# A layer norm moved from VectorE to TensorE and ScalarE beside a table gather, and a sorting network moved one stage earlier

## The chip, the cores and the metric

One core of a Trainium2 chip. The metric is the device time of one execution in microseconds (us), as the median of several runs. The core has TensorE (PE; its weight loads are listed as PEld), VectorE (DVE), ScalarE (ACT), GpSimd (POOL) and SyncE (SP), each with a queue of its own, and 16 DMA engines.

## What is computed

A graph network on 100000 nodes of 32 features and 50000 edges: four residual layers, each with a layer norm ahead. The part that matters here is the seam between the first two:

```python
x = x + _L0_gnn_ref(h, edge_index, ...)
h = jnp.maximum(_layernorm(x, axis=-1), 0.0)
x = x + _L1_gnn_ref(h, ...)        # gathers h[row], h[col]
# _L1_gnn_ref:
ef = jnp.concatenate([x[row], x[col]], axis=-1)
h = relu(batch_norm(ef @ W1 + b1, ...)); h = relu(batch_norm(h @ W2 + b2, ...))
out = segment_sum(h, row, num_segments=n)
```

The layer norm is over the 32 features of a row, with 1e-5 under the root.

## The kernel before, in words

The edges are laid out as 128 partitions by 392 columns (`W`); a column block of 8 (`CH`) is a chunk, and there are 49 chunks (`NCH`). The program is a row of stages (`Phase`), each ended by a barrier of all engines, so a stage is as long as its slowest engine. Two stages are touched.

**Gather stage** (`layer01_edges`, phase `l01`, lines 1290 to 1473). POOL issues 8 indirect gathers a chunk, 392 in all, from `agg_tab` into a ring of four buffers (line 1325, by the helper at line 1015); before chunk c it waits until DVE has used chunk c-4. SP brings `xr` and stores the sums `x1`. DVE, per chunk, adds twice (lines 1458, 1459) to have 16 rows of 32 features in each partition, then runs the layer norm in `norm_dve` (lines 895 to 903: sum, mean, centre, square, sum of squares, reciprocal, and maximum with scale), with the square root on ACT (line 908). TensorE turns the normed rows (line 1383), ACT copies them to SBUF (line 1371), TensorE multiplies by the two halves of W1 (lines 1388, 1389), ACT adds the bias into `ZT` (line 1348) and DVE takes batch norm statistics (line 1287). Beside this DVE fills 40 blocks of the node table (line 1397) and works off a generator, `program`, by `sort(n)`, which runs n of its steps: a sorting network of 50176 words (`places`, `Network.steps`) and some index arithmetic (`targets`). Three steps are placed while the square root is awaited and one at the chunk's end.

**The network.** `Network.steps` with one list has 138 compare-exchanges, each a minimum (line 300) and a maximum (line 301) with both inputs in SBUF, and copies, block transposes and sign flips between levels. With its encoding it is 145 steps of the generator; `targets` has 11 more and a last piece.

**Aggregation stage** (`layer1_rest`, phase `l1`, lines 1524 to 1859). Batch norm, the second product, segment sums; POOL scatters 392 columns into the node table (line 1705) and one more row set (line 1709) as they become ready. Then DVE loops over 25 pairs of chunks: a layer norm and edge products that fill rows of `a_tab`. Here a second run of the network (`places`, 4 + 5 steps a pair) is worked off beside it, on the result of the first. SP stores each finished chunk of rows (line 1633) and loads the next (line 1621) once the one before has landed; after all that it stores the network's result and reads it back in another layout (lines 1635, 1637), which the next stage's gathers need as indices (`b_place`).

`retire(g)` clears semaphores of finished stages on POOL (line 131). The node stage far later (lines 2599 to 2720, names `gin_n...`) already has a layer norm by centring matrix, square, averaging matrix, Ln and Exp, with rows turned. Its rows serve as prices.

Of the kernel before, what the change touches and what calls it, by code (L numbers as in the profile page):

```python
# [7 lines left out]
I32 = mybir.dt.int32  # L8
# [1281 lines left out]
def layer01_edges(g, a, A, H, QA, PB, ZT, stats, to):  # L1290
# [3 lines left out]
    with Phase(g, "l01") as ph:  # L1294
        lk, act_in, act_out = ph.sem("lk"), ph.sem("ln_in"), ph.sem("ln_out")
# [3 lines left out]
        t = norm_tiles(ph, N2)  # L1299
        ring = [ph.sb(f"ring{i}", [P, CH, D]) for i in range(NR)]  # L1300
        xr = [ph.sb(f"xr{i}", [P, N2, D]) for i in range(NL)]
        x1, h16, aT = ph.sb2("x1", [P, N2, D]), ph.sb2("h16", [P, N2, D]), ph.sb2("aT", [P, 512])
        psA, psZ = [ph.ps(f"psA{i}") for i in range(2)], [ph.ps(f"psZ{i}") for i in range(2)]
# [41 lines left out]
        def _(act):  # L1345
# [13 lines left out]

            for k in range(NX):  # L1360
                fetch(k)
            for c in range(g.NCH):
                if 1 <= c <= fills:
                    put(c - 1)
                norm_act(g, act, act_in, act_out, c + 1, N2, t)
                if c:
                    out(c - 1)
                act.wait_ge(turned, c + 1)
                if c >= 2:
                    act.wait_ge(done, c - 1)  # L1370
                act.copy(aT[c % 2][:, :], psA[c % 2][:, :]).then_inc(flat, 1)
            out(g.NCH - 1)
# [4 lines left out]
        def _(pe):  # L1377
            for c in range(g.NCH):
                pe.wait_ge(ready, c + 1)
                if c >= 2:  # L1380
                    pe.wait_ge(flat, c - 1)
                for q in range(4):
                    ins = pe.transpose(psA[c % 2][:, q * P:(q + 1) * P], h16[c % 2][:, 4 * q:4 * q + 4, :].rearrange("p t f -> p (t f)"), g.ident[:, :])  # L1383
                ins.then_inc(turned, 1)
                pe.wait_ge(flat, c + 1)
# [4 lines left out]

        @block.vector
        def _(v):
            link = Link(v, lk)

            def fill(k):
                v.wait_ge(xgot2[k % NX], 16 * (k // NX + 1))
                v.tensor_tensor(xin[k % NX][0:q_, :, :], xin[k % NX][0:q_, :, :], over(g.alone[0:q_, :], 1, BN), ALU.add).then_inc(xmade, 1)

            def places():
# [4 lines left out]
                net.encode(v, link, g.num_b[:, :].unsqueeze(1), line[:, :, :], 1, 25087.5, 16)  # L1404
# [40 lines left out]
            program = itertools.chain(places(), targets())  # L1445
# [5 lines left out]
            for c in range(g.NCH):  # L1451
# [4 lines left out]
                if c >= 2:  # L1456
                    v.wait_ge(xkept[c % 2], 16 * (c // 2))
                link.inc(v.tensor_tensor(x1c[:, 0:CH, :], xr[c % NL][:, 0:CH, :], H[:, cols, :], ALU.add))
                link(v.tensor_tensor(x1c[:, CH:N2, :], xr[c % NL][:, CH:N2, :], ring[c % NR][:, :, :], ALU.add))
                v.sem_inc(used, 1)  # L1460
                if c >= 2:
                    v.wait_ge(turned, c - 1)
                norm_dve(v, link, act_in, act_out, c + 1, x1c[:, :, :], N2, t, h16[c % 2][:, :, :], lambda: sort(3)).then_inc(ready, 1)
# [5 lines left out]
                sort(1)  # L1469
# [54 lines left out]
def layer1_rest(g, A, B, Z, ZT, QA, PB, stats, inv, rows_b):  # L1524
# [5 lines left out]
    with Phase(g, "l1") as ph:  # L1530
# [29 lines left out]
        placed, lkept = ph.sem("placed"), ph.sem("lkept")  # L1560
        net = Network(ph, g, 1, False, True)
        place = net.C[0][0:SR, :, :].rearrange("p q r -> p (q r)").bitcast(I32).unsqueeze(1)
# [47 lines left out]
        def _(sp):  # L1610
# [11 lines left out]

            sp.wait_ge(spread, 1)
# [92 lines left out]
        def _(v):  # L1716
# [67 lines left out]
            def places():  # L1784

# [1377 lines left out]
```

## Time and profile before

| | |
|---|---|
| three runs | 5980.67, 5981.77, 5991.99 us; median 5981.77 |
| profiled execution | 5995.4 us, of it 5993.6 us span from first to last instruction |
| busy share of the span | DVE 74%, POOL 74%, PE 37%, ACT 27% |
| gather stage | about 1602 to 2142 us |
| aggregation stage | about 2142 to 2751 us |
| granted TensorE clock | 0.773 of full over the span; 0.50 through the gather stage |

The stages follow one another without overlap. A view taken over the whole span mixes stages with different limits; it has to be read by windows of time.

### The profile page before, as it was taken

To read this page: it belongs to the slowest core of one execution; us is meant where nothing else is said; L and a number is where in the kernel's file an instruction comes from. 1 tells how busy PE (TensorE), PEld (TensorE's weight loads), DVE (VectorE), ACT (ScalarE), POOL (GpSimd) and SP (SyncE) were. 2 spreads that over 40 slices of the span, in tenths; PEclk is the share of its full clock that TensorE was granted. 3 is DMA by queue.
4 is the path that set the end of the run, shared out by engine and by line. 5 is a ranking of instruction groups with operands and counts; after the bars stand their busy time and mean duration, and the time that the engine had idled before them with its cause. 6 is when DMAs were issued, how large, how long until landed. Compare 5 with 4: busy or idle time off the path is not lost. (4 is left out here: it accounts for less than half of the span.)

```text
span 5993.6 us, 39982 instructions
## 1 busy us (share of the span) xinstructions
PE 2201.3 (37%) x7947; PEld 1448.7 (24%) x7947; DVE 4423.0 (74%) x8572; ACT 1588.4 (27%) x2988; POOL 4412.4 (74%) x4331
## 2 busy tenths in 40 slices
PE   0000000000622351003666777533357767775221
PEld 0000000000511120002444566433334334343110
DVE  9999997899488779997998788666756756664110
ACT  0000000222411130112332333355545545553000
POOL 7777777777777747775776777577767767775777
PEclk9999999999855565556887788655579988986555
DMA  2111111111388731234443344477757757784110
GB/s 46 29 31 36 29 27 31 25 26 25 90 121 121 105 76 39 67 91 129 108 111 95 55 63 66 69 100 99 99 76 83 92 74 82 87 85 80 48 48 19
DMA packets 641274, 417.04 MB, mean 70 GB/s; under 512 B 358465, under 2 KB 591764, under 8 KB 640263
## 3 DMA queue, kind: packets, MB, share of 16 engines
q0 software_dynamic: 138736, 87.60, 23.7%
q1 hardware_dynamic: 481724, 292.72, 16.7%
q10 hardware_dynamic: 20570, 34.17, 1.6%
q14 instruction: 177, 1.45, 0.1%
q8 instruction: 67, 1.10, 0.1%
HBM read 229.23 MB, written 187.55 MB: 70 GB/s over the span
## 5 line engine op out<-in xcount | busy, mean ns | idle before, releaser
L1015 POOL DMA_INDIRECT gin_ring<-tab,QB x784 | 792.7, 1011 | 242.9 <-issue 238.1
L1015 POOL DMA_INDIRECT c_ring<-tab,QB x784 | 779.1, 994 | 243.5 <-issue 238.4
L2015 PE MATMUL c_psU<-spline,c_hzT 97*128 97x288 f32 x1568 | 559.0, 506 | 228.5 <-DVE c_V L1970 221.1
L1705 POOL DMA_INDIRECT nodes<-H,a_out x392 | 410.3, 1047 | 162.0 <-issue 119.2
L1015 POOL DMA_INDIRECT sort_ring<-xe_tab,b_place x392 | 424.3, 1082 | 122.7 <-issue 119.2
L1015 POOL DMA_INDIRECT c_ring<-a_tab,b_place x392 | 394.7, 1007 | 154.3 <-issue 105.4
L1015 POOL DMA_INDIRECT sort_ring<-in_x_dram,sort_raw x392 | 416.2, 1062 | 119.9 <-issue 119.2
L1015 POOL DMA_INDIRECT l_ring<-agg_tab,QA x392 | 406.1, 1036 | 119.3 <-issue 119.3
L2938 POOL DMA_INDIRECT out_dram<-out_rowr,b_out x392 | 387.8, 989 | 140.9 <-issue 119.2
L1015 POOL DMA_INDIRECT l_ring<-in_x_dram,a_own x376 | 370.7, 986 | 118.7 <-issue 114.3
L2015 PEld LDWEIGHTS c_psU<-spline,c_hzT 97*128 97x128 f32 x1568 | 345.2, 235 | 361.3 <-issue 196.9
L1970 DVE TENSOR_TENSOR c_V<-c_psU,W 128x576 f32<-128x576 f32 x392 | 287.5, 754 | 105.1 <-PE c_psU L2015 70.6
L3007 DVE TENSOR_TENSOR out_rowr<-out_y,out_xin 128x256 f32<-128x256 f32 x49 | 20.8, 425 | 382.6 <-DMA out_dram<-out_rowr,b_out 382.4
L1976 DVE TENSOR_REDUCE c_T<-c_V 128x64 f32<-128x576 f32 x392 | 283.5, 744 | 0.0
L2204 PE MATMUL c_psD<-root,c_aT 128*128 128x128 f32 x784 | 155.9, 362 | 321.6 <-ACT c_aT L2194 321.6
L2204 PEld LDWEIGHTS c_psD<-root,c_aT 128*128 128x128 f32 x784 | 140.4, 263 | 346.7 <-ACT c_aT L2194 341.9
L2025 ACT COPY c_hzT<-c_psT 96x512 f32<-96x512 f32 x196 | 112.1, 581 | 338.4 <-PE c_psT L2002 337.6
L300 DVE TENSOR_TENSOR sort_x<-sort_x 98x512 f32<-98x512 f32 (+1 forms) x315 | 189.4, 601 | 10.8
L301 DVE TENSOR_TENSOR sort_x<-sort_x 98x512 f32<-98x512 f32 (+1 forms) x315 | 189.3, 601 | 10.8
L1383 PE MATMUL l_psA<-ident,l_h 128*128 128x128 f32 x196 | 54.7, 435 | 353.0 <-DVE l_h L903 353.0
L2002 PE MATMUL c_psT<-ident,c_hz 128*96 128x128 f32 x784 | 155.6, 350 | 69.3 <-DVE c_hz L1962 68.6
L243 PE MATMUL sort_w_psc<-sort_w_w2c,sort_w_rb1w 64*128 64x32 f32 x2 | 0.6, 408 | 489.9 <-DVE sort_w_rb1w L236 489.9
(607 smaller groups left out, 7759.9 us busy)
## 6 DMA issues: line engine op xcount, KB each, us to landing
a_tab<-l_rows SPq DMA_DIRECT2D x49, 468.0 KB, 3.1
tab<-c_rows SPq DMA_DIRECT2D x147, 128.0 KB, 2.1
x_lin<-c_ring SPq DMA_DIRECT2D x49, 256.0 KB, 3.2
c_din<-dst_lin SPq DMA_DIRECT2D x98, 128.0 KB, 2.9
c_ring<-tab SPq DMA_DIRECT2D x98, 128.0 KB, 3.1
c_ring<-tab,QB POOLq DMA_INDIRECT x784, 3.5
dst_lin<-c_yd SPq DMA_DIRECT2D x98, 128.0 KB, 3.2
c_xin<-x_lin SPq DMA_DIRECT2D x98, 128.0 KB, 4.6
```

Of the source, the lines that this page charges most:

```text
L300: link(v.tensor_tensor(lo, x, y, ALU.min))
L301: link(v.tensor_tensor(hi, x, y, ALU.max))
L1015: pool.indirect_dma_start(out=ring[:, at + j, :], out_offset=None, in_=table, in_offset=bass.IndirectOffsetOnAxis(ap=idx[:, w:w + 1], axis ...
L1383: ins = pe.transpose(psA[c % 2][:, q * P:(q + 1) * P], h16[c % 2][:, 4 * q:4 * q + 4, :].rearrange("p t f -> p (t f)"), g.ident[:, :])
L1705: pool.indirect_dma_start(out=g.nodes2, out_offset=bass.IndirectOffsetOnAxis(ap=A.out[:, w:w + 1], axis=0), in_=Z[:, w, :], in_offset=None ...
L1970: v.tensor_tensor(self.V[n % 3][:, :, :, :], self.psU[i % 2][:, :, 0:288].rearrange("p t (o j) -> p t o j", j=9), over(self.W01[:, at:at + ...
L1976: v.tensor_reduce(self.seg.into(c)[:, 2 * i:2 * i + 2, :], self.V[n % 3][:, :, :, :], AX.X, ALU.add).then_inc(self.added, 1)
L2002: ins = pe.transpose(self.psT[n % self.nT][0:3 * D, t * P:(t + 1) * P], self.hz[c % 2][:, 4 * u + t, :, :].rearrange("p k f -> p (k f)"), ...
L2015: ins = pe.matmul(self.psU[i % 2][:, t, 0:288], self.hzT[c % 2][:, (2 * i + t) * P:(2 * i + t + 1) * P], w[:, :, :].rearrange("p o j -> p ...
L2025: act.copy(self.hzT[c % 2][0:3 * D, u * 512:(u + 1) * 512], self.psT[n % self.nT][0:3 * D, :]).then_inc(self.flat, 1)
L2204: ins = pe.matmul(o[:, q * P:(q + 1) * P], self.aT[c % 2][:, q * P:(q + 1) * P], w[:, :], start=bias is None, stop=bias is None, skip_grou ...
L2938: pool.indirect_dma_start(out=out, out_offset=bass.IndirectOffsetOnAxis(ap=B.out[:, w:w + 1], axis=0), in_=rowr[c % NB][:, j, :], in_offse ...
```

## The change

Three things. (1) In the gather stage the layer norm no longer runs on DVE. The summed rows are turned by TensorE as they are (`turn`), ACT copies them out, TensorE centres them by a matrix (`centre`), ACT squares, TensorE averages (`average`), ACT takes Ln and then Exp with factor -0.5, and DVE does one pass, maximum and product, from PSUM into `aT` (`scale`), after which TensorE multiplies by W1 (`multiply`). The chain of chunk c-1 is finished while chunk c goes through its first half. (2) The second network run moves from the aggregation stage to the gather stage: the generator there is now network, network, `targets`, at 4 and then 2 or 3 steps a chunk. Its store and load back are the first DMAs that SP issues after the pair loads. (3) The constant row of the node fill is read from PSUM, and semaphores are also retired at the start of the gather stage.

```diff
-        t = norm_tiles(ph, N2)
+        xT, square, inverse = (ph.sb(n, [P, 512]) for n in ("xT", "square", "inverse"))
+        psA, psV, psL = ph.ps("psA"), ph.ps("psV"), ph.ps("psL")
+        psC, psZ = [ph.ps(f"psC{i}") for i in range(2)], [ph.ps(f"psZ{i}") for i in range(2)]
...
             pool.iota(line[:, 0, :], [[1, SF]], base=0, channel_multiplier=SF).then_inc(numbered, 1)
+            retire(g)
...
+            act.preload_act_table_set("natural_log_exp_and_others")
...
-            for c in range(g.NCH):
+            for c in range(g.NCH + 1):
                 if 1 <= c <= fills:
                     put(c - 1)
-                norm_act(g, act, act_in, act_out, c + 1, N2, t)
+                if c < g.NCH:
+                    act.wait_ge(turned, c + 1)
+                    act.copy(xT[:, :], psA[:, :]).then_inc(flat, 1)
+                if c:
+                    act.wait_ge(averaged, c)
+                    act.activation(inverse[:, :], psV[:, :], ACT.Ln, bias=g.eps[:, :]).then_inc(inverted, 1)
+                    act.wait_ge(inverted, 2 * c - 1)
+                    act.activation(inverse[:, :], inverse[:, :], ACT.Exp, scale=-0.5).then_inc(inverted, 1)
+                if c < g.NCH:
+                    act.wait_ge(centred, c + 1)
+                    act.activation(square[:, :], psC[c % 2][:, :], ACT.Square).then_inc(squared, 1)
                 if c:
                     out(c - 1)
...
+            turn(0)
+            centre(0)
+            for c in range(1, g.NCH):
+                turn(c)
+                average(c - 1)
+                centre(c)
+                multiply(c - 1)
+            average(g.NCH - 1)
+            multiply(g.NCH - 1)
...
+            link(v.tensor_copy(psL[:, 0:D], g.alone[:, :]))
-                v.tensor_tensor(xin[k % NX][0:q_, :, :], xin[k % NX][0:q_, :, :], over(g.alone[0:q_, :], 1, BN), ALU.add).then_inc(xmade, 1)
+                v.tensor_tensor(xin[k % NX][0:q_, :, :], xin[k % NX][0:q_, :, :], over(psL[0:q_, 0:D], 1, BN), ALU.add).then_inc(xmade, 1)
...
+            def scale(c):
+                v.wait_ge(inverted, 2 * (c + 1))
+                if c >= 2:
+                    v.wait_ge(done, c - 1)
+                v.scalar_tensor_tensor(aT[c % 2][:, :], psC[c % 2][:, :], 0.0, inverse[:, :], ALU.max, ALU.mult).then_inc(scaled, 1)
+
+            program = itertools.chain(places(line[:, :, :]), places(g.slot_a[:, :].unsqueeze(1)), targets())
...
                 v.sem_inc(used, 1)
-                norm_dve(v, link, act_in, act_out, c + 1, x1c[:, :, :], N2, t, h16[c % 2][:, :, :], lambda: sort(3)).then_inc(ready, 1)
+                v.sem_inc(ready, 1)
+                sort(4)
+                if c:
+                    scale(c - 1)
                 if c >= 2:
                     v.wait_ge(zkept, c - 1)
                     link.inc(stats_of(g, v, stats, ZT, c - 2, c - 2))
                 if c < fills:
                     fill(c)
-                sort(1)
+                sort(2 + c % 2)
+            scale(g.NCH - 1)
...
+            sp.dma_start(g.place_lin.rearrange("(p f) -> p f", f=SF), g.num_b[:, :]).then_inc(lkept, 16)
+            sp.wait_ge(lkept, 16)
+            sp.dma_start(B.place[:, :], g.place_lin.rearrange("(p w) -> p w", w=W)).then_inc(lkept, 16)
             sp.wait_ge(spread, 1)
...
-            sp.wait_ge(placed, 1)
-            sp.dma_start(g.place_lin.rearrange("(p f) -> p f", f=SF), place[:, 0, :]).then_inc(lkept, 16)
-            sp.wait_ge(lkept, 16)
-            sp.dma_start(B.place[:, :], g.place_lin.rearrange("(p w) -> p w", w=W)).then_inc(lkept, 16)
...
                 centre(j)
-                sort(4)
                 if j:
                     v.wait_ge(lk, link.n)
                     scale(j - 1)
-                sort(5)
                 variance(j)
...
-            sort(None)
```

## Rows read from the trace of the kernel before

**Rows 1.** Busy time by stretch: us, each engine's busy time and count, clock, DMA.
```profile
1602.00:2142.00 540.00, 156.22 (x392) 92.37 (x392) 421.75 (x875) 62.81 (x148) 406.62 (x393) 0.50 0.76 108
2411.00:2681.00 270.00, 0.00 (x0) 0.00 (x0) 249.59 (x709) 33.16 (x127) 208.41 (x203) 0.50 0.28 78
```

**Rows 2.** Groups by line, gather stage: count, busy us, mean ns, idle before and releaser.
```profile
L1015 POOL DMA_INDIRECT l_ring<-agg_tab,QA x392 | 406.1, 1036 | 119.3 <-issue 119.3
...
L897 DVE TENSOR_TENSOR l_ln_xc<-l_x,l_ln_s 128x512 f32<-128x512 f32 x49 | 34.0, 693 | 1.7
...
L1458 DVE TENSOR_TENSOR l_x<-l_xr,H 128x256 f32<-128x256 f32 x49 | 20.8, 425 | 86.9 <-DMA l_ring<-agg_tab,QA 82.3 <-issue 3.2 <-DVE a_out L1424 0.7
...
L908 ACT ACT_TABLE_LOAD x1 | 1.3, 1283 | 5.7 <-issue 5.7
```

**Rows 3.** Timeline inside one chunk of the gather stage: start us, us, engine, line.
```profile
1804.49 0.69 DVE L897 TENSOR_TENSOR l_ln_xc<-l_x,l_ln_s 128x512 f32<-128x512 f32 x1
1804.54 1.46 POOL L1015 DMA_INDIRECT l_ring<-agg_tab,QA  x1 [0.30 <-issue]
...
1805.95 0.69 DVE L899 TENSOR_REDUCE l_ln_var<-l_ln_sq 128x16 f32<-128x512 f32 x1
1806.31 0.94 POOL L1015 DMA_INDIRECT l_ring<-agg_tab,QA  x1 [0.31 <-issue]
```

**Rows 4.** The page's costliest groups: indirect gathers of other stages.
```profile
L1015 POOL DMA_INDIRECT gin_ring<-tab,QB x784 | 792.7, 1011 | 242.9 <-issue 238.1
...
L1015 POOL DMA_INDIRECT sort_ring<-xe_tab,b_place x392 | 424.3, 1082 | 122.7 <-issue 119.2
```

**Rows 5.** Groups by line, aggregation stage from 2411 to 2681 us.
```profile
L1705 POOL DMA_INDIRECT nodes<-H,a_out x203 | 209.8, 1034 | 61.9 <-issue 61.9
L301 DVE TENSOR_TENSOR l_x<-l_x 98x256 f32<-98x256 f32 x108 | 45.9, 425 | 3.7
```

**Rows 6.** Node stage, groups by line: Ln, the scaling from PSUM, Exp.
```profile
L2656 ACT ACTIVATE gin_nroot<-gin_nps,eps 128x512 f32<-128x512 f32 x94 | 64.6, 687 | 47.8 <-PE gin_nps L2609 47.8
...
L2692 DVE SCALAR_TENSOR_TENSOR gin_nhT<-gin_nps,gin_ninv 128x512 f32<-128x512 f32 x94 | 60.5, 686 | 118.5 <-ACT gin_ninv L2659 118.3
...
L2659 ACT ACTIVATE gin_ninv<-gin_nroot 128x512 f32<-128x512 f32 x94 | 53.5, 619 | 0.0
```

**Rows 7.** Timeline: start of the aggregation stage, ACT, then PE at the lower clock.
```profile
2146.11 0.29 ACT L1499 ACTIVATE l_bn_sd<-l_bn_var,eps 128x1 f32<-128x1 f32 x1 [4.78 <-DVE l_bn_var L1511]
...
2148.14 3.78 PE L1584 MATMUL l_psM<-ZT,w 128*128 128x512 f32 x4 [2.25 <-ACT ZT L1648]
```

**Rows 8.** Timeline: last chunk of the gather stage.
```profile
2131.57 0.43 DVE L1458 TENSOR_TENSOR l_x<-l_xr,H 128x256 f32<-128x256 f32 x1 [4.95 <-DMA l_ring<-agg_tab,QA]
...
2141.43 0.43 DVE L1287 BATCH_NORM_STATS2 stats<-ZT 128x6 f32<-128x254 f32 x1 [3.87 <-ACT ZT L1348]
```

**Rows 9.** Instructions of line 131: duration ns min, median, max; first and last start.
```profile
L131 POOLq DRAIN  x3: 118/770/15463, 2142.4 to 3795.9; - x3
L131 POOLq EVENT_SEMAPHORE_RANGE_CLEAR  x3: 246/286/632, 2143.2 to 3796.0; - x3
```

**Rows 10.** Timeline: SP's stores of rows once the network has run out, first and last.
```profile
2685.65 0.53 SPq L1633 DMA_DIRECT2D a_tab<-l_rows  x1
...
2741.46 0.51 SPq L1633 DMA_DIRECT2D a_tab<-l_rows  x1
```

**Rows 11.** Timeline: end of the aggregation stage and the next stage's first gather.
```profile
2715.56 0.98 POOL L1709 DMA_INDIRECT nodes<-l_ends,a_put  x1 [0.30 <-issue]
...
2747.98 0.33 SPq L1637 DMA_DIRECT2D b_place<-place_lin  x1
...
2751.66 0.98 POOL L1015 DMA_INDIRECT c_ring<-a_tab,b_place  x1 [35.12 <-POOLq L99]
```

**Rows 12.** Timeline: another stage's end, closed by POOL, and the next gather.
```profile
3286.51 1.62 POOL L1925 DMA_INDIRECT tab<-c_ends,b_put  x1 [20.98 <-DMA tab<-c_rows]
...
3290.72 0.99 POOL L1015 DMA_INDIRECT c_ring<-tab,QB  x1 [2.59 <-POOLq L99]
```

More of the change, by code:

```diff
@@ L1294, in layer01_edges @@
     with Phase(g, "l01") as ph:
-        lk, act_in, act_out = ph.sem("lk"), ph.sem("ln_in"), ph.sem("ln_out")
+        lk = ph.sem("lk")
+        centred, squared, averaged, inverted, scaled = (ph.sem("ln_" + n) for n in ("centred", "squared", "averaged", "inverted", "scaled"))
         got, xgot = [ph.sem(f"got{i}") for i in range(NR)], [ph.sem(f"xgot{i}") for i in range(NL)]
@@ L1377, in _, with turn, average, centre @@
         def _(pe):
-            for c in range(g.NCH):
+            def turn(c):
                 pe.wait_ge(ready, c + 1)
-                if c >= 2:
[L1381 to L1385, printed above, removed]
+                for q in range(4):
+                    ins = pe.transpose(psA[:, q * P:(q + 1) * P], x1[c % 2][:, 4 * q:4 * q + 4, :].rearrange("p t f -> p (t f)"), g.ident[:, :])
+                ins.then_inc(turned, 1)
+            def average(c):
+                pe.wait_ge(squared, c + 1)
+                pe.matmul(psV[:, :], g.mean[:, :], square[:, :], start=True, stop=True).then_inc(averaged, 1)
+            def centre(c):
+                pe.wait_ge(flat, c + 1)
+                if c >= 2:
+                    pe.wait_ge(scaled, c - 1)
+                pe.matmul(psC[c % 2][:, :], g.center[:, :], xT[:, :], start=True, stop=True).then_inc(centred, 1)
+            def multiply(c):
+                pe.wait_ge(scaled, c + 1)
                 if c >= 2:
@@ L1403, in places @@
                 net.top(v, link)
-                net.encode(v, link, g.num_b[:, :].unsqueeze(1), line[:, :, :], 1, 25087.5, 16)
+                net.encode(v, link, g.num_b[:, :].unsqueeze(1), payload, 1, 25087.5, 16)
                 yield
@@ L1559, in layer1_rest @@
         many, at, aside = ph.sb("many", [P, 1]), ph.sb("at", [P, 1]), ph.sb("aside", [P, 1], I32)
-        placed, lkept = ph.sem("placed"), ph.sem("lkept")
-        net = Network(ph, g, 1, False, True)
-        place = net.C[0][0:SR, :, :].rearrange("p q r -> p (q r)").bitcast(I32).unsqueeze(1)
+        lkept = ph.sem("lkept")
         block = ph.block()
@@ L1782, in seams @@
                 link(v.tensor_tensor(B.put[:, :], at[:, :], many[:, :], ALU.add))
-            def places():
-                word = lambda: net.X[0][0:SR, 0:1, :].bitcast(I32)
-                net.top(v, link)
-                net.encode(v, link, g.num_b[:, :].unsqueeze(1), g.slot_a[:, :].unsqueeze(1), 1, 25087.5, 16)
-                yield
-                yield from net.steps(v, link, 1, False)
-                link(v.tensor_scalar(place[:, :, :], word(), 65535, None, ALU.bitwise_and))
-                v.sem_inc(placed, 1)
-            program = places()
-            def sort(n):
-                for _ in itertools.islice(program, n):
-                    pass
             def fill():
```

14 lines of the change are left out of this document (3 added, 11 removed).

## The prediction

> **What bounds the kernel now.** The chain of waits followed back from the end covers the last stage alone, so it says nothing here. I went by the busy time in windows, then by the groups of each window, then by the timeline at the two stage ends. Since every stage ends in a barrier, each of the two is summed by itself, and the differences add.
>
> The *gather stage* lasts 540 us with DVE busy for 421.75 and POOL for 406.62 [rows 1]. DVE looks like the bound, but it isn't: ahead of its first add it waits 82.3 us in all for gathers, while POOL's idle time is issue alone, 119.3 us in 392 instructions [rows 2]. POOL never waits for a ring buffer. The stage is 392 x (1.036 + 0.304) = 525 us of gathers, with a head and a tail. So work taken from DVE is worth nothing by itself here. What can pay is the length of one gather. Undisturbed it takes 0.94 us, the mean is 1.036, so 38 us of the stage are excess. The timeline shows where it arises: the gather at 1804.54 begins while DVE runs line 897, which has two inputs in SBUF, and takes 1.46; the one at 1806.31 begins beside line 899, with one input, and takes 0.94 [rows 3]. I read this as: a gather that begins in a DVE pass with two SBUF inputs waits for that pass to end.
>
> The *aggregation stage* is two chains from 2411 us on. POOL's last scatter (line 1709) starts at 2715.56; the next stage's first gather starts only at 2751.66, and POOL waits 35.12 us of that time [rows 11]. What it waits for is DVE's pair loop with the network in it (249.59 us busy of 270 until 2681, [rows 1]), then the last pairs, the last row store at 2741.46 [rows 10], and then the place table's store and load back (line 1637 at 2747.98, [rows 11]). Here DVE and the SP tail are the bound, and POOL is next: a stage end that POOL closes takes 4.2 us from such a scatter to the next gather [rows 12], so it is 36.1 - 4.2 = 32 us behind.
>
> **The change in the aggregation stage.** The network leaves. It is 276 minimum and maximum passes of 0.425 us [rows 5] at a pitch of about 0.46 with the gap to the next, so 127 us, and 47 other passes; I put it at 155 us of DVE time. Without it the loop is as fast as it was once the network had run out: 16 stores from 2685.65 to 2741.46, 3.72 us a chunk, SP's load and store round trips being the limit [rows 10]. 49 x 3.72 = 182 us, with some 10 us for the first pair: the loop ends near 2411 + 192 = 2603. So of the 155 us only what lies above POOL's chain counts. The store and load back of the places go to SP's queue ahead of its wait for the segment sums; they need one round trip each (3.7 us from the landing side of line 1637 to the barrier's end [rows 11]), in a stretch where SP has its pair loads behind it and waits for DVE. Queued behind them are the first three row loads, needed only after 2411. I cost them at nothing; if that cover were gone they would cost 7 us on a loop that has 100 us to spare.
>
> POOL now closes the stage. Its scatters get shorter too, since they no longer meet the network: the 203 of this window take 1.034 us against 0.98 for the last ones [rows 5, 11]. Some of that excess belongs to the loop's own passes, so I take 0.044 x 203 = 9 us (bounds 0 and 11). Line 1709 then starts at 2715.56 - 9 = 2706.6. With the 4.2 us of a stage end, the next stage starts at 2710.8 instead of 2751.66: **41 us** gained, bounds 32 and 43.
>
> One thing is added at the start of this stage: ACT's table for Sqrt isn't loaded any more when it begins. In the gather stage the load (1.283 us) was issued ahead of the first wait [rows 2]; here ACT is idle 4.78 us before line 1499 [rows 7], so I cost it at 0, and at 1.3 if it came behind the wait. The Trainium skill (ScalarE: Activation LUTs, What ACT_TABLE_LOAD costs) puts a switch to a different set at about 2.66 us with its drain and says that the load stands right before the activation that needs it. Going by that page the sum would be 2.7 us less of a gain if the wait came first, and the row of line 908 shows that it need not.
>
> **The change in the gather stage.** *DVE's load.* Out go five passes of 128x512 a chunk (lines 895, 897, 898, 899, 903, each like the 0.693 of line 897, [rows 2]), and some 0.45 us of small ones: 3.9 us a chunk. In come one pass from PSUM of 0.686 [rows 6] and the second network. A chunk now has the adds (0.9 us), 6.5 steps of 155/145 = 1.07 us (7.0), the scaling (0.65), statistics (0.35) and the fill (0.75): 9.6 us. The 302 steps of both networks with `targets` fit in the 318 that 49 chunks offer, so nothing is left for the end. A chunk of gathers is 8 x 1.34 = 10.7.
>
> *The new wait.* DVE waits in `scale` for the inverse root of the chunk before. From `ready`: four transposes 1.15 us; the averaging product, which at the lower clock occupies PE for 1.7 and is readable after about 2.1 (two products of 512 columns, four passes, take 3.78 us at the clock of this stretch, [rows 7]); Ln 0.687 and Exp 0.619 [rows 6]: 4.7 us with the hops. DVE arrives after four steps, 3.7 to 4.4 us. It waits up to 1.0 us, on average some 0.6. Behind it on DVE stand statistics, fill and the next adds, and for the adds POOL waits, four buffers later. 9.6 + 0.6 = 10.2 us a chunk is still under the gathers, and the ring carries single chunks over. PE has 7.2 us a chunk (transposes 1.15, two products 1.7, W1 2.3), ACT about 4. So POOL stays the bound.
>
> *The gathers.* Two-input passes a chunk before: two adds of 0.42, three norm passes of 0.69, the fill 0.81, 4 steps of the network (8 x 0.42). If gathers began at random, one would wait the sum of half the squares over the chunk's length: (0.36 + 1.44 + 0.66 + 1.4)/2/10.7 = 0.18 us; the row says 0.096, a factor of 0.53. After: two adds and 13 exchange passes, (0.36 + 2.3)/2/10.4 = 0.128, times 0.53 is 0.068. The scaling and the fill drop out, one input being in PSUM. A gather would take 1.01 us, and the stage 392 x 0.026 = **10 us** less. Bounds: 1.082, in the stage where DVE does hardly anything but a larger network, is 18 us more; 0.94 without any excess is 38 less, and excluded by 240 us of exchange passes left; 1.011, the node stage [rows 4], is what I arrive at. I keep -20 to +18.
>
> *Ends.* `retire` now stands before the first gather: drain and clear, 0.12 to 0.77 and 0.25 to 0.63 us (the 15.5 is a drain behind gathers) [rows 9]; 1.2 us lost. The last chunk's chain is longer. Before, from the adds done (2132.3) to the last statistics (2141.9) 9.5 us [rows 8]. After: turn 1.15, average of chunk 47 1.7, centre 1.7, W1 of chunk 47 which waits for its scaling at 5.4 and then takes 2, average 2.1, Ln and Exp 1.35, scaling 0.7, W1 2.1 (as many columns as one product of 512), bias and statistics 1.0: 14.8 at the lower clock. **5 us** lost, 2 if the clock is full.
>
> **Sum** against the profiled execution: 5995.4 - 41 - 10 + 5 + 1 = 5950. Its distance to the median of the runs, 13.6 us, is kept: 5981.8 - 45 = 5937 us.
>
> **Rivals.** (a) *The exchanges hurt as much as the norm did.* Gathers go to 1.05 or more instead of 1.01, +5 to +18 us in the gather stage, total 5952 to 5965. For it: 57% of DVE's time is now in two-input passes, and 1.082 exists. Against: each such pass is 0.42 long where the norm's were 0.69. (b) *DVE becomes the bound of the gather stage*, slower than before: `scale` waits for a chain through three engines, and if the inverse came 7 us after `ready` and not 4.7, a chunk would take DVE 12.5, the ring would run dry and POOL would wait for `used`. It decides against POOL from 10.5 us a chunk; the whole kernel is slower than before from 525 + 35 = 560 us, that is 11.9 a chunk; at 12.5 it is 47 x 1.8 = 85 us longer, total 6020. Against: every piece of the chain has a row. A mild form, 11.2 a chunk, gives 5970. (c) *The aggregation stage doesn't shed its tail*: something other than POOL holds it, for instance ACT or the stores at higher DMA load; each 10 us of it is 10 us. At the loop's rate of 3.72 it would have to be 60% slower. Half the gain lost: 5958. (d) *Both gains are larger*: gathers at 0.985 and no excess left in the scatters, 5925.
>
> **How the numbers follow.** The forecast, 5928 to 5947, 0.62; (a) 0.14; (d) 0.10; (c) 0.05; (b) 0.09, of which 0.02 still faster, 0.03 within 0.2% of before and 0.04 slower. The range reaches from (d)'s 5920 to the end of (a), 5963. A difference under 0.2%, 12 us, can't be told from none by this measurement. Faster by more than that 0.93, same 0.03, slower 0.04.
>
> **What would show it.** The place table's load before 2411 us, line 1709 followed by the next stage's first gather within 5 us, and row stores 3.7 us apart: then the aggregation step is right. In the gather stage: POOL's idle time issue alone and a mean near 1.01 with DVE still waiting for gathers, or else POOL waiting on DVE's `used`, which is (b). DVE's idle time before the scaling shows whether the chain takes 4.7. It is wrong if the two-input reading is wrong, since then the gathers stay at 1.036 or go anywhere.

## The result and the profile after

The changed kernel takes **5935.18 us** (median of 4 runs, 5934.39 to 5940.3) against 5981.22 us for the kernel before on the same chip (4 runs): ratio 0.9921, 95% interval 0.9908 to 0.9933, so 46 us or 0.8% faster. The profiled execution took 5934.39 us with a span of 5932.3.

First the busy time by stretch (columns as in [rows 1]); the first line is the gather stage, the other two are the row loop of the aggregation stage and what comes after it.

```profile
1602.00:2133.00 531.00, 275.22 (x588) 128.44 (x588) 413.68 (x908) 146.40 (x247) 394.63 (x394) 0.65 0.70 109
2402.00:2600.00 198.00, 0.00 (x0) 0.00 (x0) 152.89 (x579) 52.12 (x197) 152.25 (x151) 0.50 0.53 159
2600.00:2703.00 103.00, 0.30 (x1) 0.30 (x2) 0.31 (x2) 0.00 (x0) 77.09 (x79) 0.50 0.05 10
```

DVE is as busy in the gather stage as before (413.68 against 421.75 us): the second network took the room that the norm left. PE's granted clock there is 0.65 where it was 0.50. In the aggregation stage DVE has stopped before 2600, while POOL goes on for 100 us more.

The groups by line of the gather stage (columns as in [rows 2]):

```profile
L1015 POOL DMA_INDIRECT l_ring<-agg_tab,QA x392 | 393.9, 1005 | 120.6 <-issue 120.6
L301 DVE TENSOR_TENSOR l_x<-l_x 98x256 f32<-98x256 f32 x216 | 92.0, 426 | 7.4
...
L1479 DVE SCALAR_TENSOR_TENSOR l_aT<-l_psC,l_inverse 128x512 f32<-128x512 f32 x49 | 33.9, 692 | 27.1 <-ACT l_inverse L1376 26.2
...
L1495 DVE TENSOR_TENSOR l_x<-l_xr,H 128x256 f32<-128x256 f32 x49 | 20.9, 426 | 55.1 <-DMA l_ring<-agg_tab,QA 54.4
```

A gather takes 1.005 us instead of 1.036, POOL's idle time is still issue alone, DVE still waits for gathers (54.4 us, before 82.3), and for the inverse it waits 26.2 us in all. The new layer norm, with its chain through three engines, did not make DVE the bound.

The two stage ends, from the timeline (start, duration, engine, line):

```profile
2120.31 0.42 DVE L1496 TENSOR_TENSOR l_x<-l_xr,l_ring 128x256 f32<-128x256 f32 x1
...
2126.89 1.02 PE L1395 MATMUL l_psV<-l_square,mean 128*128 128x512 f32 x2
...
2131.82 0.42 DVE L1287 BATCH_NORM_STATS2 stats<-ZT 128x6 f32<-128x254 f32 x1 [1.47 <-ACT ZT L1351]
...
2132.82 1.28 ACT L1538 ACT_TABLE_LOAD   x1 [1.09 <-PEq L99]
...
2136.50 0.29 ACT L1538 ACTIVATE l_bn_sd<-l_bn_var,eps 128x1 f32<-128x1 f32 x1 [2.40 <-DVE l_bn_var L1550]
...
2270.53 0.33 SPq L1662 DMA_DIRECT2D b_place<-place_lin  x1
...
2582.98 2.38 SPq L1673 DMA_DIRECT2D a_tab<-l_rows  x3
...
2699.89 0.98 POOL L1745 DMA_INDIRECT nodes<-l_ends,a_put  x1 [0.30 <-issue]
...
2702.42 0.23 DVE L2135 COPY c_whole<-b_pfx 128x128 f32<-128x128 f32 x1 [118.94 <-PEq L99]
2703.05 0.98 POOL L1015 DMA_INDIRECT c_ring<-a_tab,b_place  x1 [2.18 <-POOLq L99]
```

From the last scatter to the next stage's first gather it is 3.16 us, where it was 36.1 ([rows 11]), and DVE had been waiting for 118.94 us: POOL closes the stage. The place table is loaded by 2271, long before. The stores of rows follow each other every 3.7 us (3.68 from 2424.6 to 2575.5), as forecast. ACT's table load has ended 2.4 us before its activation starts.

Where the time went, in one table. All values but the totals are worked out from the first and last starts that the tile's view gives for the three indirect groups, as in these rows of the changed kernel (duration min/median/max in ns, first and last start in us):

```profile
L1015 POOL DMA_INDIRECT l_ring<-agg_tab,QA x392: 940/947/1463, 1604.9 to 2117.1; - x196
L1015 POOL DMA_INDIRECT c_ring<-a_tab,b_place x392: 940/944/1714, 2703.1 to 3215.3; - x196
L1741 POOL DMA_INDIRECT nodes<-H,a_out x392: 982/983/1717, 2175.8 to 2698.6; - x196
```

"Gathers" is from the first to the last start of the first row (part of G); "G" from the first gather to the first scatter (the gather stage with the head of the next); "A" from the first scatter to the next stage's first gather. "Total" is the median of the runs, each beside the kernel before of its own set.

| kernel | gathers | G | A | G+A | total | before |
|---|---|---|---|---|---|---|
| before | 524.3 | 581.3 | 566.0 | 1147.3 | | 5981.2 |
| after | 512.2 | 570.9 | 527.3 | 1098.2 | 5935.2 | 5981.2 |
| network alone (e1) | 597.0 | 677.7 | 525.7 | 1203.4 | 6050.6 | 5988.7 |
| norm alone (e2) | 504.9 | 563.8 | 565.2 | 1129.0 | 5972.7 | 5988.7 |
| e2 + passes, two SBUF inputs (e3) | 511.1 | 570.1 | 564.1 | 1134.2 | 5967.9, one run | 5988.7 |
| e2 + passes, one PSUM input (e4) | 502.8 | 567.0 | 564.4 | 1131.4 | 5972.3, one run | 5988.7 |
| after, second set | 511.7 | 571.8 | 527.0 | 1098.8 | 5934.2 | 5981.4 |
| fill from SBUF (e5) | 515.9 | 574.6 | 527.3 | 1101.9 | 5942.0 | 5981.4 |
| slack used (e6) | 510.3 | 569.3 | 533.1 | 1102.4 | 5942.0 | 5981.4 |
| broadcasts in PSUM (e9) | 510.9 | 570.2 | 521.9 | 1092.1 | 5930.1 | 5981.4 |
| after, third set | 510.3 | 569.2 | 527.1 | 1096.3 | 5933.7 | 5983.2 |
| scaling early (e7) | 540.2 | 617.3 | 527.8 | 1145.1 | 5980.9 | 5983.2 |
| scaling late (e11) | 510.4 | 571.9 | 529.1 | 1101.0 | 5937.0 | 5983.2 |
| product in PSUM (e10) | 512.9 | 572.7 | 521.6 | 1094.3 | 5935.2 | 5983.2 |

G+A fell by 49.1 us; the medians fell by 46.0, 47.2 and 49.5 in the three sets. So these two stages hold all of it. The three profiles of the changed kernel differ by 1.9 us in "gathers", 2.6 in G and 0.3 in A: that is the noise against which a single profile is to be read. The profiled execution of before was 61 us longer than that of after; the other 12 us lie in later stages whose code is the same. One of them, with 784 gathers from `tab`, took 1052.5 us from its first to its last gather before, and between 1038.8 and 1050.6 in the thirteen other profiles.

### The profile page after: what moved, and what is told of

Its sections match the earlier page's. It is cut to its first block and busy times, and to the rows that moved or that the text cites. A ratio compares the mean times of both kernels' runs of the same rounds, so it can differ in the third digit from the quotient of the medians.

```text
span 5932.3 us, 40170 instructions
## 1 busy us (share of the span) xinstructions
PE 2323.1 (39%) x8143; PEld 1486.2 (25%) x8143; DVE 4272.1 (72%) x8279; ACT 1674.4 (28%) x3087; POOL 4384.8 (74%) x4331
## 3 DMA queue, kind: packets, MB, share of 16 engines
q8 instruction: 69, 1.13, 0.1%
## 5 line engine op out<-in xcount | busy, mean ns | idle before, releaser
L1015 POOL DMA_INDIRECT l_ring<-agg_tab,QA x392 | 393.9, 1005 | 120.6 <-issue 120.6
```

Of the source, the lines that this page charges most:

```text
L1015: pool.indirect_dma_start(out=ring[:, at + j, :], out_offset=None, in_=table, in_offset=bass.IndirectOffsetOnAxis(ap=idx[:, w:w + 1], axis ...
```

## The experiments

**Is the change two gains, or one that needs the other?** e1 takes the network's move alone, e2 the norm's alone.

e1, against the kernel before (with the edits of the diff in `layer1_rest`):
```diff
-            program = itertools.chain(places(), targets())
+            program = itertools.chain(places(line[:, :, :]), places(g.slot_a[:, :].unsqueeze(1)), targets())
...
-                norm_dve(..., lambda: sort(3)).then_inc(ready, 1)
+                norm_dve(..., lambda: sort(4)).then_inc(ready, 1)
...
-                sort(1)
+                sort(2 + c % 2)
```


> Only the second network moves to the gather stage (6 to 7 steps a chunk); the layer norm stays whole on DVE. Theory (DVE had to be relieved first): a chunk of DVE in the gather stage was 421.75 / 49 = 8.6 us busy plus about 0.7 us of idle time that is not the wait for gathers; with 3.2 us more of the network it is about 12.6 us, over the 10.7 us of 8 gathers, so that POOL comes to wait for the release of a ring buffer, the stage takes about 49 x 12.6 = 617 us instead of 524 (+93) and the aggregation stage gives back 39: total about 6030 us (6000 to 6050). Rival (the move is worth its 39 us wherever the norm is, DVE's waits take up the network): about 5943 us, gathers following each other without a wait.

Measured: 6050.62 us, ratio 1.0109 (1.0093 to 1.0124), 62 us *slower*. Groups by line, POOL, in the stretch of the stage:

```profile
L1015 POOL DMA_INDIRECT l_ring<-agg_tab,QA x392 | 412.6, 1053 | 185.6 <-issue 109.6 <-DVEq L1460 76.0
```

POOL now waits 76.0 us for `used`. G is 96 us longer and A 40 shorter (expected 39). The 93 us expected for the stage were forecast from the first to the last gather, and there it is 73; the other 24 come behind the last gather, where DVE still has its last chunks to do. Together that is +56 us where +54 was expected; the total, +62 in its set, ended 0.6 us above the range. The rival is out.

e2, against the changed kernel (`layer1_rest` as before the change):
```diff
-            program = itertools.chain(places(line[:, :, :]), places(g.slot_a[:, :].unsqueeze(1)), targets())
+            program = itertools.chain(places(line[:, :, :]), targets())
...
-                sort(2 + c % 2)
```


> Only the layer norm moves to TensorE and ScalarE; the second network stays in the aggregation stage. Theory (a gather is lengthened by the DVE passes with two SBUF inputs that it meets): with some 155 us of such passes fewer than in the changed kernel the gathers take about 0.975 us instead of 1.005 and the stage about 500 us from the first to the last gather, 24 less than before the change; less 1.3 for the earlier retire and 2 for the longer tail that makes about -21 us: about 5960 us. The aggregation stage is as before the change (609 us from its start to the next stage's first gather, scatters about 1.045 us). Rival (what lengthens a gather is something else, the DMA traffic of the stage for one, and the change's 12 us come only from the norm's products): gathers stay at 1.005, 5970 us.

Measured: 5972.72 us, ratio 0.9976 (0.9967 to 0.9985), 16 us faster. Gathers take 0.986 us (expected 0.975, the changed kernel 1.005); "gathers" is 19.4 us shorter than before (expected 24); A is unchanged within 0.8 us. So the second network does lengthen the gathers, by 5 to 7 us against the three profiles of the changed kernel, but by less than I forecast. The total alone would not have told: 16 us lie between the 21 of the theory and the 12 of the rival. It is the 0.986 that speaks against the rival's 1.005.

Alone +62 and -16 us, together -46: the network's move pays only because the norm has left DVE. The 39 us of A come in e1 too; they are a gain only as long as DVE's chunk in the gather stage stays under POOL's.

**What lengthens a gather?** e3 and e4 add the same five passes a chunk to e2 and differ in one operand (`spare` is 392 columns of PSUM):
```diff
+                for _ in range(5):
+                    link(v.tensor_tensor(spare, A.pfx[:, :], A.last[:, :], ALU.max))   # e3
+                    link(v.tensor_tensor(spare, spare, A.last[:, :], ALU.max))         # e4
```


> As e2, with five extra DVE passes a chunk that compute nothing of the result: maximum of two 128x392 tiles, both read from SBUF, written to PSUM, some 0.58 us each, 142 us in the stage. Theory (a gather that begins during a pass with two SBUF inputs waits for its end): 2.9 of 10.3 us are such a pass, mean rest 0.29 us, so +0.08 us a gather, about 1.05 us, and the stage about 30 us longer than in e2 (20 to 35). Rival (only DVE being busy or its writes matter): the same lengthening here and in e4.

> As e3, but one of the two inputs of the five extra passes is read from PSUM; length, number, order and output are the same. Theory: gathers and stage as in e2, within 3 us. Rival (DVE's busy time lengthens the gathers): as in e3.

Groups by line of the gather stage, e3 and then e4:

```profile
L1015 POOL DMA_INDIRECT l_ring<-agg_tab,QA x392 | 392.9, 1002 | 120.6 <-issue 120.6
...
L1510 DVE TENSOR_TENSOR l_psL<-a_pfx,a_last 128x392 f32<-128x392 f32 x245 | 140.6, 574 | 6.7
```
```profile
L1015 POOL DMA_INDIRECT l_ring<-agg_tab,QA x392 | 384.5, 981 | 120.7 <-issue 120.7
...
L1510 DVE TENSOR_TENSOR l_psL<-l_psL,a_last 128x392 f32<-128x392 f32 x245 | 140.2, 572 | 6.7
```

The same number of passes of the same length: 8.3 us between e3 and e4 in "gathers", while e4 is 2.1 us below e2. In e4, 79 gathers began in such a pass with more than 0.16 us of it left, and none of them took over 0.96. DVE's busy time costs a gather nothing; the second SBUF input does. (In G only 3.1 us lie between e3 and e4, and e4 lies 3.2 us above e2: with the passes DVE had only 19.3 us of waiting for gathers left and ended later. The single total of e3 lies below that of e4; by the spread of totals, below, it says nothing.) In the profiles of e2 and e4 the shortest gather took 0.943 us, in the others 0.938 to 0.940. Counted above the shortest gather of each run, the excess of all 392 is 17.0 us in e2, 24.4 in e3 and 14.9 in e4, so that the passes of e3 cost 7.5 us by this count. The direction is as expected, the size is not: 6.2 to 7.5 us over e2 where I had put 30. The timeline of the changed kernel says why:

```profile
1627.85 0.42 DVE L300 TENSOR_TENSOR l_x<-l_x 98x256 f32<-98x256 f32 x1
1628.19 0.94 POOL L1015 DMA_INDIRECT l_ring<-agg_tab,QA  x1 [0.30 <-issue]
...
1647.33 0.43 DVE L300 TENSOR_TENSOR l_x<-l_x 98x256 f32<-98x256 f32 x1
1647.40 1.18 POOL L1015 DMA_INDIRECT l_ring<-agg_tab,QA  x1 [0.30 <-issue]
...
1717.91 0.42 DVE L300 TENSOR_TENSOR l_x<-l_x 98x256 f32<-98x256 f32 x1
1718.12 1.03 POOL L1015 DMA_INDIRECT l_ring<-agg_tab,QA  x1 [0.30 <-issue]
```

With R us of the pass left, the gather takes R + 0.82, and never less than 0.94: R = 0.36 gives 1.18, R = 0.21 gives 1.03, R = 0.08 nothing. So the first 0.13 us of waiting are free, and a short pass costs far less than its length. In the gather stages of all fourteen profiles, 2776 gathers began more than 0.045 us into an exchange, an add, a norm pass, a fill from SBUF or an extra pass of e3, all with two SBUF inputs, and 2773 of them took what this sum says, to 0.02 us. Of the 143 that began within the pass's first 0.045 us, 137 were not held.

The Trainium skill (SBUF — State Buffer, SBUF: two separate sides) says that DVE and GpSimd share a port pair, that a DVE operation in a 2-port mode, or one with two SBUF inputs against a GpSimd operation that reads SBUF, locks it, and that the later of the two blocks until the first is done. The rows agree for a gather that begins in the pass. They don't bear out that the whole rest of the pass is lost. Nor do they show the other direction: more than 200 of the 245 passes of e3 began while a gather was running, and the passes took 0.574 us, against 0.572 in e4.

Two SBUF inputs are not the only case. Passes of the kinds TENSOR_SCALAR and COPY, with one input and their output in SBUF, hold a gather too: of 132 gathers in the fourteen profiles that began in one with more than 0.16 us left, 121 took R + 0.82. In the changed kernel ten gathers lost 1.4 us to them. Reductions, transposes and batch norm statistics, also with one input in SBUF, held none of the 313 gathers that began in one. Below, R is 0.21 and the gather takes 1.03.

```profile
1657.88 0.29 DVE L357 TENSOR_SCALAR l_x<-l_x 98x256 f32<-98x256 f32 x1
1657.96 1.03 POOL L1015 DMA_INDIRECT l_ring<-agg_tab,QA  x1 [0.30 <-issue]
```

By that law and starts at random, one every 1.3 us, a pass of length L costs (L - 0.13)^2 / 2.6: 245 passes of 0.574 us would be 18.6 us. Measured were 6.2 to 8.3. The starts are not at random, because the hold itself sets the next one. A held gather ends 0.82 us after the pass, and the next begins 0.30 us later, at R + 1.12. The passes of e3 begin 0.608 us apart, so that two more have ended at R + 1.22: the next gather has 0.10 us left, which is free. Here are the five passes of one chunk, merged into one line, and the three gathers that begin in them:

```profile
1688.48 3.00 DVE L1510 TENSOR_TENSOR l_psL<-a_pfx,a_last 128x392 f32<-128x392 f32 x5
1688.55 1.31 POOL L1015 DMA_INDIRECT l_ring<-agg_tab,QA  x1 [0.30 <-issue]
...
1690.16 0.95 POOL L1015 DMA_INDIRECT l_ring<-agg_tab,QA  x1 [0.30 <-issue]
1691.41 0.95 POOL L1015 DMA_INDIRECT l_ring<-agg_tab,QA  x1 [0.30 <-issue]
```

Of the 49 trains of five passes, 39 held one gather, ten held none and no train held two; that makes 9.3 us in all. The exchanges come 0.46 us apart, where the same working gives 3 x 0.46 - 1.12 = 0.26 us left for the next gather, again and again as long as the train lasts: in the changed kernel 69 of the 199 gathers that began in an exchange had 0.25 to 0.27 us left, and took 1.07 or 1.08.

**What was the fill's constant worth?** e5 takes back one operand:
```diff
-                v.tensor_tensor(xin..., xin..., over(psL[0:q_, 0:D], 1, BN), ALU.add)
+                v.tensor_tensor(xin..., xin..., over(g.alone[0:q_, :], 1, BN), ALU.add)
```


> The changed kernel, with the fill's constant read from SBUF again, so that 40 passes of 125x640 (0.8 us) have two SBUF inputs. Theory: (0.80 - 0.13)^2 / 2.6 = 0.17 us a pass, 40 passes, 7 us if the starts are spread at random: gathers 1.005 -> 1.02, total +3 to +9 us. Rival (the fill's operand does nothing): within 1.5 us.

Measured: 5942.04 us, 7.9 over the changed kernel of the same set; "gathers" 4.2 us longer, the mean 1.015 instead of 1.004. Counted in the timeline, 22 gathers begin in a fill and are held for 6.6 us in all, close to the 7 of the theory; in the changed kernel 23 begin in it and lose 0.2. The stage shows less than the 6.6, since the gathers meet other passes at other points, and G+A is only 3.1 us longer. The rest of the 7.9 lies outside these stages and isn't explained by it.

**Is the aggregation stage bound by POOL alone?**
```diff
-            sp.dma_start(g.place_lin..., g.num_b[:, :])          # both place DMAs, from ahead of the row loop
+            sp.dma_start(g.place_lin..., g.num_b[:, :])          # to behind it
...
                 centre(j)
+                for _ in range(4):
+                    link(v.tensor_copy(psM[1][:, :], psM[0][:, :]))
```


> The changed kernel, with the two place DMAs put back at the end of SP's queue and four DVE copies of 128x512 from PSUM to PSUM (0.7 us each, 25 pairs, 70 us, nothing of the result) in the row loop of the aggregation stage. Theory (POOL's scatters alone set the end of that stage, with 112 us between the end of the loop and that of the stage): the loop ends 20 to 55 us later, near 2610 to 2645, the stage where it did (2700), total within 3 us of the changed kernel. Rival (the stage's gain came from DVE's work itself, or from the place DMAs that no longer stand at the end): 20 us or more longer.

Measured: 5942.03 us, 7.9 over the changed kernel, where I had said 3 at most. Timeline of SP, then POOL's group from 2402 to 2600 us in e6, and after it the same of the changed kernel:

```profile
2636.46 2.88 SPq L1670 DMA_DIRECT2D a_tab<-l_rows  x3
2639.39 0.42 SPq L1671 DMA_DIRECT2D place_lin<-num_b  x1
2643.30 0.33 SPq L1673 DMA_DIRECT2D b_place<-place_lin  x1
```
```profile
L1741 POOL DMA_INDIRECT nodes<-H,a_out x147 | 153.4, 1044 | 44.8 <-issue 44.8
```
```profile
L1741 POOL DMA_INDIRECT nodes<-H,a_out x151 | 153.2, 1014 | 46.1 <-issue 46.1
```

The loop ends at 2639 instead of 2585, and POOL's end is still 60 us behind it; the stage closes 3.2 us after the last scatter, as in the changed kernel. So the slack is real and the place DMAs are hidden even at the end of the queue. But A is 6.1 us longer, because the scatters in that stretch take 1.044 instead of 1.014 us, though the copies read PSUM: 51 scatters begin in a copy and lose 0.05 us in all. (G happens to be 2.5 us shorter; the totals, 5939.47 to 5952.7 against 5930.41 to 5936.33, don't overlap.) Counted in the timeline, line 1842 (128x512, two SBUF inputs, 25 passes in both kernels) is met by 19 scatters here and by 6 in the changed kernel, 7.3 against 1.9 us in all, and line 1854 by 19 and 15, 3.0 against 2.2: together 6.2 us more. The 19 scatters begin with 0.42 and 0.61 us of line 1842 left, in turn, so the copies brought DVE's pair into a fixed phase with POOL's beat. *Which* passes a descriptor instruction (POOL's DMA_INDIRECT, a gather or a scatter) meets is a matter of phase, and the phase can move with anything on DVE.

**How much room did DVE have?** e7 and e11 move network steps across the wait for the inverse: `sort(4)` ahead and `sort(2 + c % 2)` behind become `sort(2)` and `sort(4 + c % 2)` in e7, `sort(6 + c % 2)` and nothing in e11.

> The changed kernel, with two network steps instead of four between the sums and the ReLU of the chunk before (and two more behind it), so that DVE waits for the inverse in each chunk. Theory (DVE has about 0.8 us a chunk left below the 10.45 us of 8 gathers; beyond that it bounds the stage): the wait grows by the 1.7 us of two steps, DVE's chunk to about 11.5 us, POOL waits for the release of a ring buffer, and the stage takes 49 x 11.5 = 563 us instead of 512: 25 to 60 us longer, forecast 5980. Rival (DVE's waits are free since POOL bounds the stage): within 3 us of the changed kernel.

> The changed kernel, with all six or seven network steps ahead of the ReLU, so that DVE hardly waits for the inverse (26 us in the changed kernel). Theory (DVE has time left, POOL bounds the stage): 512 us from the first to the last gather as before, 4 us either way for the gathers' phase, total within 5 us. Rival (the 26 us of waiting for the inverse are part of the stage's time): 10 us or more faster.

Groups by line of the gather stage, e7 and then e11:

```profile
L1015 POOL DMA_INDIRECT l_ring<-agg_tab,QA x392 | 394.7, 1007 | 148.2 <-issue 114.2 <-DVEq L1497 34.0
...
L1479 DVE SCALAR_TENSOR_TENSOR l_aT<-l_psC,l_inverse 128x512 f32<-128x512 f32 x49 | 33.9, 692 | 112.1 <-ACT l_inverse L1376 112.1
```
```profile
L1015 POOL DMA_INDIRECT l_ring<-agg_tab,QA x392 | 392.2, 1000 | 120.6 <-issue 120.6
...
L1479 DVE SCALAR_TENSOR_TENSOR l_aT<-l_psC,l_inverse 128x512 f32<-128x512 f32 x49 | 33.9, 691 | 14.3 <-ACT l_inverse L1376 12.8
```

e7: 5980.94 us, ratio 0.9998 to before (0.9989 to 1.0007). Its wait for the inverse grew from 26 to 112 us, 1.75 a chunk, and G by 48 us: two steps on the wrong side of one wait cost all that the change brings. POOL is held for only 34 us and "gathers" is 30 longer, not 51; the other 18 us appear behind the last gather, since POOL runs four buffers ahead and DVE has those left to do. With 11.1 us a chunk (9.3 in the changed kernel, worked out further down, and 1.75 more) DVE is above POOL's 10.45, and the first 1.1 us a chunk of the added wait were covered. e11: half of the 26 us of waiting is gone and nothing is gained (5937.02, within 5 us): below POOL's pace DVE's waits are free.

**A version that beats both?** By the law above, the cheap way is to give DVE's passes a PSUM operand. e9 does so in the aggregation stage:
```diff
-        s, var, rs = (ph.sb(f"ln_{n}", [P, 2 * CH]) for n in ("s", "var", "rs"))
+        var = ph.sb("ln_var", [P, 2 * CH])
+        s, rs = psN[:, 408:408 + 2 * CH], psN[:, 440:440 + 2 * CH]
+        lastP = psN[:, 8:8 + W]
...
+            link(v.tensor_copy(lastP, A.last[:, :]))     # and A.linked into the spare columns of two banks, linkP
...
-                link.inc(v.tensor_tensor(x_, x_, over(A.linked[:, cols], 2, D), ALU.mult))
+                link.inc(v.tensor_tensor(x_, x_, over(linkP(cols), 2, D), ALU.mult))
...
-                link(v.tensor_tensor(whole[:, cols, :], z_, over(A.last[:, cols], 2, D), ALU.mult))
+                link(v.tensor_tensor(whole[:, cols, :], z_, over(lastP[:, cols], 2, D), ALU.mult))
```


> The changed kernel again, as the base of the other three: about 46 us under the kernel before, as in the first measurement.

> The changed kernel, with the small operands of four DVE lines of the aggregation stage (row sums, reciprocals, the marks linked and last) kept in PSUM, so that 73 passes of 128x512 (0.7 us) and 49 of 128x256 (0.43 us) have one SBUF input in place of two; three copies of up to 392 columns are added while DVE waits. Theory, from the law that the runs on the added passes showed (a gather that starts in such a pass with R us left takes R - 0.13 us longer): one descriptor instruction starts every 1.3 us, so a pass of length L costs (L - 0.13)^2 / 2.6 us: 73 x 0.125 + 49 x 0.035 = 11 us at most, if those starts are spread at random; forecast 8 us less in the 524 us of scatters, total 8 us under the changed kernel. Rival (the scatters are held by something else, as DMA or the H tile that they read): no difference.

Measured: 5930.14 us against 5934.15 (5 runs each, 5927.5 to 5932.33 and 5930.41 to 5936.33). POOL's scatters from 2402 to 2600 us:

```profile
L1745 POOL DMA_INDIRECT nodes<-H,a_out x154 | 152.1, 988 | 47.0 <-issue 47.0
```

0.988 us, where the changed kernel has 1.014: the stretch is nearly free of excess, and A is 5.1 us shorter, a part of the 8 forecast; the three profiles of the changed kernel agree on A within 0.3 us. In the total 4 us stand beside ranges that overlap, and the kernel of e10, which has the same edit, shows no gain in its set: a faster A is shown, a faster kernel is not.

e10 goes on to the last subtraction of a pair, which 23 scatters had met in both kernels (it also moves the marks `linked` into one bank):
```diff
-                link.inc(v.tensor_tensor(x_, x_, over(linkP(cols), 2, D), ALU.mult))
+                if j >= 2:
+                    v.wait_ge(made, j - 1)
+                link.inc(v.tensor_tensor(product[j % 2][:, 0:n, :], x_, over(linkP(cols), 2, D), ALU.mult))
...
-                v.tensor_tensor(z_, z_, x_, ALU.subtract).then_inc(made, 1)
+                v.tensor_tensor(z_, z_, product[j % 2][:, 0:n, :], ALU.subtract).then_inc(made, 1)
```


> The changed kernel once more, as the base of the other three of this set: 46 us under the kernel before.

> As the kernel with the broadcasts in PSUM, and the product x_ * linked of each pair goes to one of two PSUM banks, so that the last subtraction of a pair (25 passes, 0.68 us) has one SBUF input too. In the changed kernel and in the one with the broadcasts that subtraction was met by 23 scatters, 3.4 to 3.6 us in all. Theory (a scatter waits only for a pass that it starts in): those 3.5 us go, if the scatters don't meet another pass in place of it; forecast 3 us under the kernel with the broadcasts, 7 under the changed kernel. Rival (scatters and DVE's pairs are locked in phase, so that the time goes to the next pass with two SBUF inputs): no gain beyond the 4 us that the broadcasts gave.

Measured: 5935.21 against 5933.71 in its set, A 521.6: nothing beyond e9. The rival holds. Timeline of e10 (L1793 adds two SBUF tiles, L1794 and L1795 read PSUM):

```profile
2204.58 1.04 DVE L1793 TENSOR_TENSOR H<-H,l_rows 128x512 f32<-128x512 f32 x1
...
2205.09 1.40 POOL L1746 DMA_INDIRECT nodes<-H,a_out  x1 [0.30 <-issue]
...
2206.80 0.98 POOL L1746 DMA_INDIRECT nodes<-H,a_out  x1 [0.30 <-issue]
...
2208.08 1.02 POOL L1746 DMA_INDIRECT nodes<-H,a_out  x1 [0.30 <-issue]
...
2208.91 1.04 DVE L1793 TENSOR_TENSOR H<-H,l_rows 128x512 f32<-128x512 f32 x1
...
2209.41 1.40 POOL L1746 DMA_INDIRECT nodes<-H,a_out  x1 [0.31 <-issue]
```

DVE's pair takes 4.33 us, and so do three scatters: 1.40 + 0.98 + 1.02 + 3 x 0.30 = 4.30. Undisturbed they would take 3 x 1.28 = 3.84. POOL has locked to DVE's beat: through 22 pairs the long scatter begins 0.50 to 0.52 us after L1793. In e9 the three took 1.31, 1.13 and 0.98, the same sum, and the first began 0.60 to 0.62 us after that pass; in the changed kernel the pair takes 4.39 us and it is 0.54 to 0.57. The 3.5 us that the subtraction gave up went to L1793 (7.3 to 9.6 us over 23 scatters) and to the scan (0.3 to 1.3). While the two are locked, three scatters take what DVE's pair takes: taking away one meeting moves the time to the next, and only a shorter pair (4.39 to 4.33 us in e9) makes them faster.

## Why the prediction was right, and where it missed

The forecast was 5937, measured 5935.18. By the traces its four terms add up to -47.8 us where it had -45: the aggregation stage gave 2 us less than forecast, the gathers 2 more, and the tail cost 3 less. That the total came within 2 us of the median is in part that these cancel. By its own steps:

- **Aggregation stage, -41**: -39.0 from this stage's first DVE instruction to the next stage's first gather (2132.86 to 2703.05 against 2142.46 to 2751.66). POOL closes it, as said: its end sheds 32.9 us (forecast 32), the last gap being 3.2 instead of 4.2. **The scatters were mis-sized**: 9 us forecast, 5.8 measured. I put nearly all of the stretch's excess on the network, but in the changed kernel the loop's own passes still cost 0.03 us a scatter there (1.014), and e9 took most of that away.
- **Loop end near 2603**: it ends at 2585.4. Less the 9.6 us by which the stage starts earlier, the forecast is 2593, so it came 8 us sooner (3.68 us a chunk instead of 3.72, and the last three stores within 2 us), to no effect; e6 shows 60 us more to spare even after 54 us of delay.
- **Place DMAs at 0**: right, and e6 shows that they would be hidden at the end of the queue too, once POOL closes the stage.
- **Table load at 0**: right, and the 2.7 us by the Trainium skill's page on ScalarE (ScalarE: Activation LUTs, What ACT_TABLE_LOAD costs) would have been wrong here: the load of 1.28 us starts at 2132.82, and the activation that needs it at 2136.50, after 2.40 us of waiting for DVE.
- **Gathers, -10**: -12.1 us (1.005 us each, forecast 1.01). The mechanism is shown by e3 against e4, but my wording, "waits for that pass to end", overstates it: 0.13 us of the wait are free, and some passes with one SBUF input hold a gather too. The factor 0.53, taken from the row of before, stood for that free part without my knowing it. With (L - 0.13)^2 in place of L^2 and random starts, the same sum gives 0.105 us a gather before and 0.061 after, and the rows have 0.096 and 0.065. The factor carried over because the mix of passes did not change enough to upset it, which is partly luck; where I went without it, in e3, I was off by a factor of four to five.
- **DVE's chunk, 9.6 + 0.6 us**: the wait for the inverse is 26.2 / 49 = 0.53 us. **DVE's own work was mis-sized**: a chunk lasts 512.2 / 49 = 10.45 us, of which DVE waits 54.4 / 49 = 1.11 for gathers, so it needs 9.3 with the wait and 8.8 without. The bound "from 10.5 us a chunk" is right in kind: e7 puts 1.75 us onto each chunk and POOL waits for `used`. DVE had 1.1 us a chunk to spare, more than the forecast's 0.5.
- **Ends**: `retire` cost 1.3 us (1.2 forecast). **The tail was mis-sized**: +5 forecast, +2.0 measured (11.5 us from the last adds to the last statistics, before 9.5). I priced all its products at the lower clock, and named 2 us for the full one. Over the stage the granted clock is 0.65 instead of 0.50, with PE busy for 275 us instead of 156. The first averaging product after the last adds still ran at the lower clock; from 2126 on the granted clock was 0.99, and the second one took half as long:

```profile
2121.84 1.92 PE L1395 MATMUL l_psV<-l_square,mean 128*128 128x512 f32 x2
...
2126.89 1.02 PE L1395 MATMUL l_psV<-l_square,mean 128*128 128x512 f32 x2
```
```profile
2126.00:2132.00 6.00, 3.04 (x10) 1.66 (x10) 1.40 (x4) 2.26 (x4) 0.00 (x0) 0.99 0.00 0
```

  Three products of the chain fell into that stretch: W1 of chunk 47, the last average and the last W1 took about 1 us each to be readable, where I had put 2 or 2.1. That is the 3 us.

Of the rivals, (a) had the direction and not the size: exchanges do hurt, but the whole second network costs 5 to 7 us of gathers. (c) and (d) did not come. (b), DVE as the bound, did not come, but e1 and e7 are that case: e1 is 62 us slower than before, e7 level with it.

## What to carry to other kernels

Before work is moved onto an engine, count that engine's time per turn of the loop against the bound of the stage it goes to: here one half of the change was worth +62 us alone, -46 with the other half. A wait costs nothing up to that bound and its full length above it, so place independent work ahead of the wait (four steps instead of two were worth 47 us). Where GpSimd's gathers or scatters bound a stage, look for DVE passes with two SBUF inputs, put the small operand into PSUM, and read the timeline for a common beat first: where the two are locked, a removed meeting only moves.

## What the runs showed beyond that

- A gather that starts with R us left of a two-SBUF-input pass takes R + 0.82 us, at least 0.94. A pass that starts beside a running gather is not lengthened (0.574 us in e3, 0.572 in e4).
- 140 us of added passes cost only 6 to 8 us in the stage, since of five passes in a row at most one held a gather: the first hold puts the next gather 0.10 us ahead of a pass's end.
- POOL can lock to DVE's period: three scatters in 4.33 us in e9 and e10, whichever of the pair's passes has two SBUF inputs.
- Copies from PSUM to PSUM held no scatter themselves (0.05 us over 51) but made the stage 6.1 us longer: scatters then met other passes more often, at a fixed phase.
- Left open: why total times spread by some 10 us between executions, most visibly in the 784 gathers from `tab` (1038.8 to 1052.5 us). A phase that settles differently each time would fit, but no run here tested it.
